# Heads stage of a graph network: one small transpose changes its place in TensorE's queue

**Profile.** The page is one execution under the profiler, slowest core; times in us unless marked ns, Lnnn a source line. Parts: engine busy times, 40 slices in busy tenths (PEclk is TensorE's granted clock), DMA queues, the critical chain, the costliest instruction groups (busy, mean ns, idle before and its releaser), DMA issues. The chain is left out here.

```text
span 1566.4 us, 26838 instructions
## 1 busy us (share of the span) xinstructions
PE 1412.8 (90%) x7996; PEld 827.9 (53%) x7996; DVE 1200.7 (77%) x2770; ACT 1076.6 (69%) x2481; POOL 435.3 (28%) x1002
## 2 busy tenths in 40 slices
PE   6998589999999999999999999999999867599992
PEld 5665345445444454554544544554544425478882
DVE  3325588888888888888888888888888879666676
ACT  3213278787787787787877878787888753577781
POOL 1010143333333333333333333333333313311110
PEclk9999789999999999999999999999999988777885
DMA  8000000000000000000000000000000000000002
GB/s 145 17 1 0 0 15 15 22 22 15 21 16 21 15 22 21 15 22 15 21 22 15 22 15 21 21 16 21 15 21 1 1 1 1 1 1 1 0 1 54
DMA packets 41992, 27.09 MB, mean 17 GB/s; under 512 B 31616, under 2 KB 33152, under 8 KB 41856
## 3 DMA queue, kind: packets, MB, share of 16 engines
q1 hardware_dynamic: 39872, 24.79, 6.0%
q10 hardware_dynamic: 1984, 0.66, 0.2%
HBM read 23.08 MB, written 2.36 MB: 16 GB/s over the span
## 5 line engine op out<-in xcount | busy, mean ns | idle before, releaser
L678 ACT ACTIVATE pr<-ex,ng 128x512 f32<-128x512 f32 x576 | 411.9, 719 | 189.1 <-POOL ng L450 123.1
L1261 DVE CUSTOM_DVE_ANT_0 sc<-bank,A 128x512 f32<-128x512 f32 x576 | 374.2, 687 | 162.9 <-PE bank L914 161.3
L1312 DVE SCALAR_TENSOR_TENSOR ex<-sc 128x512 f32<-128x512 f32 x576 | 372.7, 688 | 0.0
L729 PE MATMUL bank<-ident,pr 128*128 128x128 f32 x2560 | 364.5, 284 | 4.1 <-ACT pT_all L644 2.3
L729 PEld LDWEIGHTS bank<-ident,pr 128*128 128x128 f32 x2560 | 282.9, 144 | 152.0 <-issue 121.3
L644 ACT COPY pT_all<-bank 128x512 f32<-128x512 f32 x576 | 305.0, 582 | 28.0 <-PE bank L729 28.0
L445 POOL TENSOR_SCALAR pb<-mx 128x2 f32<-128x2 f32 x288 | 133.6, 464 | 680.3 <-DVE mx L1261 676.9
L984 PE MATMUL bank<-pT_all,xd 128*64 128x512 f32 x1024 | 262.1, 611 | 0.0
L910 PEld LDWEIGHTS bank<-x_st_all,hr 64*128 64x128 f32 x512 | 48.1, 184 | 211.1 <-issue 165.7
L446 POOL TENSOR_SCALAR pn<-mx 128x2 f32<-128x2 f32 x288 | 146.7, 509 | 0.0
L910 PE MATMUL bank<-x_st_all,hr 64*128 64x512 f32 x512 | 128.7, 499 | 6.9 <-DVE mx L1261 5.4
(11 more groups left out here) (167 smaller groups left out, 1852.1 us busy)
## 6 DMA issues: line engine op xcount, KB each, us to landing
hb<-rc_rows SPq DMA_DIRECT2D x128, 128.0 KB, 2.8
G<-in_x_dram SPq DMA_DIRECT2D x4, 512.0 KB, 9.1
X<-in_x_dram SPq DMA_DIRECT2D x4, 512.0 KB, 6.8
out_dram<-X SPq DMA_DIRECT2D x16, 128.0 KB, 2.2
A<-in_adj_dram SPq DMA_DIRECT2D x4, 256.0 KB, 4.3
rc_rows<-rrow SPq DMA_DIRECT2D x64, 4.0 KB
v_st_all<-in_L_gnn_Wh_dram ACTq DMA_DIRECT2D x4, 128.0 KB, 6.0
wo_all<-in_L_gnn_W_out_dram SPq DMA_DIRECT2D x1, 256.0 KB, 2.8
```

What stands on the lines that cost most here:

```text
L678: act.activation(pr[:, 2 * f + h, :], ex[:, 2 * f + h, :], ACT.Exp, bias=ng2[:, f, h:h + 1], scale=-GROW, accum_out=h_ls[:, i % 2, h, t:t ...
L729: return pe.transpose(to, of, ident[0:parts, 0:parts])
L1261: dve.tensor_tensor_reduce(sc[:, 2 * f + h, :], banks[h][:, :], A[:, t, :], 1.0, LOWEST, ALU.mult, ALU.max, mx2[:, f, h:h + 1]).then_inc(h ...
L1312: dve.scalar_tensor_tensor(out=ex[:, 2 * f + h, :], in0=sc[:, 2 * f + h, :], scalar=0.0, in1=sc[:, 2 * f + h, :], op0=ALU.is_equal, op1=AL ...
```

**Starting point.**

| what | before |
| --- | --- |
| median of 3 runs | 1575.23 us (1568.23 to 1580.4) |
| the profiled execution's own time | 1568.22 us |
| its span | 1566.4 us |
| TensorE matmul (PE) busy | 1412.8 us, 90% |
| VectorE (DVE) busy | 1200.7 us, 77% |
| ScalarE (ACT) busy | 1076.6 us, 69% |
| from 266 to 1140 us (874 us of the heads stage): PE busy | 849.16 us |
| DVE busy, ACT busy there | 734.96 us, 695.22 us |
| granted TensorE clock there | 1.00 |

**Computes.**

```python
def gat_layer(x, graph, W, b):
    h = x @ W
    s = jnp.einsum('bnd,bmd->bnm', h, h) * graph
    s = jnp.where(s == 0.0, NEG_INF, s)
    a = jax.nn.softmax(s, axis=2)
    return jnp.einsum('bnm,bmd->bnd', a, h) + b
heads = jax.vmap(lambda W, b: gat_layer(flow_x, graph, W, b))(Wh, bh)
...
x = jax.nn.leaky_relu(cat, negative_slope=0.01)
out = gat_layer(x, graph, W_out, b_out)
...
x = _layernorm(x + _L0_gnn_ref(x, adj, ...), axis=-1)
x = _layernorm(x + _L1_gnn_ref(x, adj, L1_gnn_Wh, L1_gnn_bh, L1_gnn_W_out, L1_gnn_b_out), axis=-1)
x = _layernorm(x + _L2_gnn_ref(x, adj, L2_gnn_W), axis=-1)
x = _layernorm(x + _L3_gnn_ref(x, adj, ...), axis=-1)
```

**Modification.** The transpose of the reciprocals moves within TensorE's queue from t=1, behind the eight transposes, the features and the batch's transposes, to t=2 of the same pair, between the scores and the eight transposes. Its waits go with it, with the step numbers one higher.

```diff
                             pe.matmul(banks[6 + h][:, :], wm_raw[rows, iz % 4, h * HID:(h + 1) * HID], pxn[rows, :],
                                       start=True, stop=True).then_inc(h_Z, 1)
+                    if t == 2 and 0 <= i - 1 < PAIRS:
+                        pe.wait_ge(h_rcp, i)
+                        if i - 1 >= 2:
+                            pe.wait_ge(h_z, 2 * (i - 2))
+                        if g % 16 == 10 and g // 16 + 1 < B:
+                            pe.wait_ge(h_xl, g // 16 + 2)
+                        if g % 16 == 14 and (g - 28) // 16 >= 0:
+                            pe.wait_ge(h_gn, min((g - 28) // 16 + 1, B))
+                        transpose(banks[6][0:2 * T, 0:P], h_rc[:, (i - 1) % 4, :, :].rearrange("p u t -> p (u t)"))\
+                            .then_inc(h_rct, 1)
                     if 0 <= g - 2 < STEPS_ALL:
                         f = g % 2
                         for h in range(2):
...
                             pe.wait_ge(h_z, 2 * (i - 2))
                         sides(g // 16 + 1)
-                    if t == 1 and 0 <= i - 1 < PAIRS:
-                        pe.wait_ge(h_rcp, i)
-                        if i - 1 >= 2:
-                            pe.wait_ge(h_z, 2 * (i - 2))
-                        if g % 16 == 9 and g // 16 + 1 < B:
-                            pe.wait_ge(h_xl, g // 16 + 2)
-                        if g % 16 == 13 and (g - 28) // 16 >= 0:
-                            pe.wait_ge(h_gn, min((g - 28) // 16 + 1, B))
-                        transpose(banks[6][0:2 * T, 0:P], h_rc[:, (i - 1) % 4, :, :].rearrange("p u t -> p (u t)"))\
-                            .then_inc(h_rct, 1)
```

**Outcome.** The edit saved 1.3% of the run time.

The changed kernel took 1551.32 us (median of 4 runs, 1549.62 to 1561.58), the kernel before beside it 1576.89 us (1568.23 to 1580.4): ratio 0.9873, 95% interval 0.9834 to 0.9912, so 1.3% faster (the two medians by themselves stand at 0.984). The two profiled executions took 1549.62 and 1568.22 us, a difference of 18.6 us. The heads stage, from the first scores to the last (starts of line 910), fell from 1073.0 to 1054.9 us, by 18.1 us: nearly all of it is there.

The account below looks back on a forecast made before the run. The prediction took TensorE to set the pace in the heads stage. From 1575 us it took 10.5 for the low half's wait and 4 for the cheaper place, a little short for a later wait: 1562 us, range 1552 to 1575.

Parts of the forecast that it names:

- a wait in the middle of TensorE's queue: Heads stage, step 9 of 16: the transpose's wait for VectorE's low half should go at t=2, and the gain reach the end.
- The size of that wait: Step 9 of 16, one head pair in four: 0.71 us each, 15 times, about 10.5 us saved.
- The cost of the place: TensorE's queue, 49 pairs not waiting for gTs: 0.21 us at t=1 against 0.12 at t=2, some 4 us saved.
- the wait for G: Step 13 of 16: the transpose's 0.44 us wait goes but gains nothing, as TensorE waits that much longer for gTs.
- The rival: At t=2 waits reappear and all 64 transposes cost their full 0.27 us, nothing won at t=1: 1592 us; slower: 0.07.
- a later wait: End of the sum: the forecast was taken a little short, to 1562 us, for what such a wait eats.

**Why the prediction was right on the cause and short on the size.**

**The cause: a wait in the middle of TensorE's queue, once in 16 steps.** The prediction said that in one pair of heads in four, at step 9 of the 16 steps of four pairs, the small transpose held TensorE's queue until VectorE had read bank 6 (the low half of the transposed batch), and that the wait would vanish at t=2. It did. Moving the transpose in those pairs alone shortened the heads stage by 14.6 us, of 18.1 for the whole change; moving it in all the other pairs won 0.20 us in a round of 16 steps, against 0.97 with those pairs alone. So this wait is the main cause of the shorter time. Everything behind the stalled transpose, the product with the values and then the scores that VectorE was waiting for, didn't need it. "TensorE: Matmul & The Clock Gate" of the Trainium skill (Part 3, "What overlaps and what doesn't") says that matmuls start and end strictly in program order; the trace agrees, as the product started 0.20 us behind the stalled transpose though its own operands were ready: with the transpose out of the way it starts while VectorE is still at the low half.

**The size of that wait was read too small.** The prediction took 0.71 us, the idle time that the trace prints. The steps say 0.87: step 9 took 4.376 us, the same step (t=1) of a plain pair, one without such a wait, 3.506. Rows of the kernel before show where the rest is, the first two from step 9 and the third, the same matmul of the features, from a plain pair:

```profile
707.14 0.40 PE L889 MATMUL bank<-x_st_all,m_st 128*128 128x512 f32 x1
...
708.24 0.27 PE L729 MATMUL bank<-ident,h_rc 128*8 128x128 f32 x1 [0.71 <-DVE x_st_all L1242]
...
739.29 0.40 PE L889 MATMUL bank<-x_st_all,m_st 128*128 128x512 f32 x1
```

The idle time is counted from the end of the features' matmul, 707.14 + 0.40, to 708.24. Without a wait the transpose starts 0.23 us after the start of that matmul (739.29 to 739.52 in a plain pair), so it overlaps its last 0.17 us. A stall costs that overlap too: 1.10 - 0.23 = 0.87 us. There are 15 such stalls, so they cost 13 us and not the predicted 10.5. This term of the sum is the step that was sized wrong, and the larger part of what the sum lacked.

**The cost of the place was right by luck.** The prediction reckoned 0.21 us saved at t=1 less 0.12 us spent at t=2, 0.09 a pair. Measured is 0.11 a pair, from other terms. At t=1 the transpose had cost only 0.11 us net: without it the product starts 0.33 us after the features, with it 0.44. At t=2 it costs 0.05 and not 0.12. Before, and after:

```profile
741.31 0.39 PE L914 MATMUL bank<-x_st_all,hr 64*128 64x512 f32 x2
...
742.65 1.08 PE L998 MATMUL bank<-hf,wo_all 128*64 128x512 f32 x4
```

```profile
699.49 0.40 PE L914 MATMUL bank<-x_st_all,hr 64*128 64x512 f32 x2
...
700.89 1.08 PE L998 MATMUL bank<-hf,wo_all 128*64 128x512 f32 x4
```

The scores' last matmuls and the eight transposes stood 0.32 us apart already (741.31 to 741.63 before), and now the small one starts 0.33 us after them (699.49 to 699.82) and the eight 0.11 us later, of which the run to the matmul behind it takes 0.06 back (1.02 us before, 0.96 after). By the starts of the single transposes, the second of the eight used to start 0.16 us after the first, and each later one 0.11 us after the one ahead of it; with the small one in front, they all stand 0.11 us apart. The 0.05 us spent at t=2 came back at t=3, which the prediction hadn't seen. There the projection's weight load starts 0.07 us after VectorE's hl both times (744.35 and 744.42 before, 702.54 and 702.61 after), and hl ends 0.05 us sooner after the scores, since VectorE got the scores of t=2 earlier. This reading rests on the rows alone; it was not tested.

**No gain from the wait for G: right.** In another pair of four, at step 13, the transpose waited for VectorE's write of G, the heads' output. The prediction said that this wait would go too and gain nothing, since TensorE would wait as much longer for gTs, ScalarE's copy of that output, at t=2. Step 13 lost 0.71 us and step 14 took 0.71 us more. TensorE arrived earlier at line 998 and waited there for ScalarE's gTs, whose place is behind the exponentials and hangs on nothing that became faster: it starts 6.05 us after the first scores of step 13 before the change and after it. Before:

```profile
721.88 0.51 PE L910 MATMUL bank<-x_st_all,hr 64*128 64x512 f32 x2
...
727.93 0.58 ACT L694 COPY gTs<-bank 64x512 f32<-64x512 f32 x1
...
728.66 1.08 PE L998 MATMUL bank<-hf,wo_all 128*64 128x512 f32 x4 [0.68 <-ACT gTs L694]
```

After:

```profile
711.35 0.50 PE L910 MATMUL bank<-x_st_all,hr 64*128 64x512 f32 x2
...
713.68 0.42 DVE L1286 TENSOR_TENSOR G<-bank,bo_bc 128x256 f32<-128x256 f32 x1
...
714.75 0.50 PE L910 MATMUL bank<-x_st_all,hr 64*128 64x512 f32 x2
...
717.40 0.58 ACT L694 COPY gTs<-bank 64x512 f32<-64x512 f32 x1
...
718.13 1.08 PE L998 MATMUL bank<-hf,wo_all 128*64 128x512 f32 x4 [1.34 <-ACT gTs L694]
...
719.14 0.50 PE L910 MATMUL bank<-x_st_all,hr 64*128 64x512 f32 x2
```

With gTs copied ahead of the exponentials the same move shortened the heads stage by 29.1 us, not 18.1. The difference, 11.0 us, is about 15 x 0.71.

**The rival didn't come.** The prediction's path to a slower kernel had the waits return at t=2, and the eight transposes and ScalarE's copies held for the full 0.27 us each time. None of TensorE's waits after the change is for bank 6, and the transpose costs 0.05 us there.

**The sum.** By what was measured: 15 x 0.87 + 0.11 in each of some 47 pairs (the 15 and 32 plain ones) = 13 + 5.2 = 18.2 us, against 18.1 in the heads stage. The prediction had 10.5 + 4, and then took off 1.5 us for a later wait, though it had left the pairs that wait for gTs out of its 4 us already. So it said 1562 us with 1552 as its low end, and 1551.32 us was measured, 0.7 us below that end; as a ratio to the 1575.23 us that it started from, the measured 0.9873 gives 1555 us, within its range. It held a change within 1% the likeliest, at 0.59, and gave 0.34 to one of over 1%, which came. The medians stand 25.6 us apart, more than the traces' 18.6; the interval of the ratio (13.9 to 26.2 us of 1576.89) holds both. In the profiled executions most of the scatter sits behind the heads stage, as the last section shows.

**What to carry to other kernels.**

Where one engine sets the pace, look in its queue for instructions that wait for another engine and that the next ones don't need, and move them behind work that has to be done anyway, to where their wait has run out. Price such a stall by the distance between the starts of the instructions on either side, against the same pair of instructions without a wait: the printed idle time leaves out the overlap that is lost with it. Before counting the gain, follow the queue to its next wait; one that hangs on something else (here a copy on ScalarE) takes it back, and moving that copy too gives it out again.

**What the runs showed that was not expected.**

A small transpose has no price of its own. Every one lasts 0.27 us in the trace, but the same one cost 0.11 us of the queue between features and product, 0.20 us between product and scores and 0.05 us between scores and other transposes. "TensorE: Matmul & The Clock Gate" of the Trainium skill (Part 4, PE-mode transpose) gives about 275 ns for a transpose in one kernel's context, beside 390 ns for 128x128 bf16 in isolation. The rows here have 269 to 275 ns for a float32 block of 128x8, close to the former; this is a duration and not what the queue pays.

The stages behind the heads took 297.5 to 311.9 us in the seven profiled executions, from the start of the last scores to the end of the span, in no order of the edits, which don't touch them; that scatter of 14 us is nearly as large as the change's effect. The three longest come from one chip, but on that chip too the kernel with only the low half's pairs moved took from 1551.88 to 1563.71 us. The scatter goes with the granted clock of TensorE in the last 200 us: 0.75 or 0.76 in the four executions of 297.5 to 301.1 us, 0.73, 0.71 and 0.70 in those of 306.1, 309.7 and 311.9 us. The longest, of the run with only the low half's pairs moved (stretch, length, busy us of PE, PEld, DVE, ACT and POOL, granted clock, DMA):

```profile
1350.00:1562.00 212.00, 176.96 (x1013) 153.68 (x1012) 138.41 (x364) 133.09 (x281) 17.77 (x64) 0.70 0.05 11
```

and the shortest, of the kernel before with the early copy:

```profile
1356.00:1553.00 197.00, 162.27 (x1010) 140.87 (x1010) 137.76 (x363) 131.98 (x280) 17.66 (x64) 0.76 0.05 11
```

The same 1,010 or so matmuls keep TensorE busy 15 us longer at a mean granted clock of 0.70 than at 0.76. So steps were compared here within the heads stage, where the clock is 1.00 (266 to 1140 us).

Even there it fell once. In the run that moved all but the low half's pairs, the granted clock was 1.00 up to 1148.7 us and 0.55 over the next 3.8 us, so near the lower level of 1.2 GHz:

```profile
1140.00:1148.70 8.70, 6.97 (x43) 3.46 (x42) 6.77 (x17) 6.17 (x16) 2.02 (x6) 1.00 0.00 1
1148.70:1152.50 3.80, 3.80 (x17) 2.15 (x14) 2.52 (x6) 1.14 (x5) 1.32 (x3) 0.55 0.23 75
```

TensorE had waited 1.73 us for gTs just before, up to 1147.35 us. The changed kernel had the same wait of 1.73 us at the same step, up to 1133.53 us, and kept a granted clock of 1.00 from 1133 to 1141 us. That one dip made the step 1.6 us longer; why it fell in one and not in the other is open.
